# 16-head attentions on eight cores: head strips filled by DMAs, and key chunks weighed in pairs

### Which function is being tuned?

```python
def _L0_attn_ref(x, Wq, Wk, Wv, Wo, bo):          # x: (2, 1024, 128), 16 heads of 8
    q, k, v = split_heads(x @ Wq), split_heads(x @ Wk), split_heads(x @ Wv)
    scores = jnp.einsum('bhqd,bhkd->bhqk', q, k)
    scores = jnp.where(causal, scores, -jnp.inf)
    attn = jax.nn.softmax(scores / np.sqrt(HD).astype(np.float32), axis=-1)
    ctx = jnp.einsum('bhqk,bhkd->bhqd', attn, v)
...
def _forward(hs, q_w, q_b, k_w, k_b, v_w, v_b, o_w, o_b, ...):   # 16 heads of 4
    scores = jnp.einsum('bhsk,bhtk->bhst', Q[..., :KPH], K) / math.sqrt(KPH)
    attn = jax.nn.softmax(scores, axis=-1)
    ao = jnp.einsum('bhst,bhtv->bhsv', attn, V)
...
x = _layernorm(x + _L0_attn_ref(x, ...))
x = _layernorm(x + _L0_ffn_ref(x, ...))
x = _layernorm(x + _L1_attn_ref(x, ...))
x = _layernorm(x + _L1_ffn_ref(x, ...))
```

### What does the change do?

Strips by DMAs, pairs of chunks, a ring of four.

The matrices `pick`, the steps `keys` and `queries` and the buffers `kc` are gone. `copy_strips` copies eight rows at a time from `hi` and `lo` into `kpad` and `qp`, with twelve DMAs for a half of the keys of a group and twelve for the same half of its queries. Group 0 is copied by SyncE inside the projection phase, groups 1 to 3 at the head of SyncE's program in the attention phase, ahead of its walk through the steps. `top` takes the queries from `qp` through the identity. Two chunks are taken off the list for weighing at once, after a lag of three, with four buffers of exponentials.

```diff
+def copy_strips(sp, hb, layer, g, x, nq):
+    a = slice(BANK * x, BANK * x + BANK)
+    for j in range(HG):
+        head = slice(HD * (HG * g + j), HD * (HG * g + j) + HD)
+        for n, src in enumerate((hb.hi[0], hb.lo[0], hb.hi[0])):
+            r = 32 * j + HD * (n + 1)
+            sp.dma_start(hb.kpad[r:r + HD, g, j, a].bitcast(F32), src[head, a].bitcast(F32))\
+              .then_inc(hb.s_strip[layer][g][x], 16)
+    if BANK * x < nq:
+        a = slice(BANK * x, min(BANK * x + BANK, nq))
+        for j in range(HG):
+            head = slice(HD * (HG * g + j), HD * (HG * g + j) + HD)
+            for n, src in enumerate((hb.hi[1], hb.hi[1], hb.lo[1])):
+                r = 32 * j + HD * (n + 1)
+                sp.dma_start(hb.qp[r:r + HD, g, a].bitcast(F32), src[head, a].bitcast(F32))\
+                  .then_inc(hb.s_strip[layer][g][x], 16)
...
     with ph.block() as block:                       # project_phase
-        if load:
-            block.sync(load.sync)
-            block.gpsimd(load.gpsimd)
+        @block.sync
+        def _(sp):
+            if load:
+                load.sync(sp)
+                sp.wait_ge(load.s_queries, 1)
+                sp.wait_ge(load.s_planes, 1)
+            for x in range(NB):
+                for n, (kind, a, cols) in enumerate(units):
+                    if kind < 2 and a == BANK * x:
+                        banks.read(sp, banks.place(n))
+                copy_strips(sp, hb, layer, 0, x, nq)
...
@@ attention_steps
-            if len(lagging) > LAG:
-                timed.append((n + done / total, lagging.pop(0)))
-                done += HG * job.width(c)
+            if len(lagging) > LAG + 1:
+                for _ in range(2):
+                    chunk = lagging.pop(0)
+                    timed.append((n + done / total, chunk))
+                    done += HG * jobs[chunk[1]].width(chunk[2])
...
-        for x in job.halves:
-            if (job.g, x) not in made:
-                made.add((job.g, x))
-                timed.append((n - 2 + KEYS_AT + 0.1 * x, ("keys", job.g, x)))
-        timed.append((n - 2 + KEYS_AT + 0.25, ("queries", n, 0)))
...
-RING, OUTPUTS = 3, 4
+RING, OUTPUTS = 4, 4
...
@@ attention_phase
         @block.sync
         def _(sp):
+            for g in range(1, G):
+                if clear:
+                    sp.wait_ge(s_clear, g)
+                    for j in range(HG):
+                        r = slice(32 * j + MROW, 32 * j + MROW + 1)
+                        sp.dma_start(kpad[r, g, j, :].bitcast(F32), kpad[r, 0, j, :].bitcast(F32)).then_inc(hb.s_strip[layer][g][0], 16)
+                for x in range(NB):
+                    copy_strips(sp, hb, layer, g, x, nq)
             for kind, n, i in steps:
...
-                if kind in ("queries", "top"):
+                if kind == "top":
...
-                    pe.matmul(w[:, 0:job.qw], hb.pick[:, 2, job.g], hb.hi[1][:, a], start=True, stop=False)
-                    last_pass = pe.matmul(w[:, 0:job.qw], hb.pick[:, 3, job.g], hb.lo[1][:, a], start=False,
-                                          stop=kind == "queries")
+                    pe.matmul(w[:, 0:job.qw], K.identr[:], qp[:, job.g, job.q0:job.q0 + job.qw], start=True, stop=False)
...
                     if i == 0:
-                        banks.read(pe, work["queries", n, 0])
-                        for y in job.halves:
-                            pe.wait_ge(s_kd[keys_no[job.g, y]], HG if keys_no[job.g, y] < DIRECT else 16 * HG)
+                        for y in sorted({job.q0 // BANK, *job.halves}):
+                            ones = 16 * HG if clear and job.g and not y else 0
+                            pe.wait_ge(hb.s_strip[layer][job.g][y], strips_copied(y, nq) + ones)
```

More of the change, by code:

```diff
@@ L160, in __init__ @@
         self.pack = sb("pack_sb", [P, 32])
-        self.rows = sb("rows_sb", [P, HG])
-        self.onerow = sb("onerow_sb", [P, HG + 1])
         self.hi = [sb(f"{x}hi", [P, S], F32R) for x in "kq"]
         self.lo = [sb(f"{x}lo", [P, S], F32R) for x in "kq"]
-        self.pick = sb("pick", [P, 4, G, P], F32R)
+        self.s_strip = [[[nc.alloc_semaphore(name=f"strips{layer}_{g}_{x}") for x in range(NB)] for g in range(G)]
+                        for layer in range(2)]
         self.kpad = sb("kpad", [P, G, HG, S], F32R)
@@ L171, in __init__, with strips_copied @@
         self.ctc = sb("ctc", [P, S])
+def copy_strips(sp, hb, layer, g, x, nq):
[14 more added lines that the diff above has]
+                  .then_inc(hb.s_strip[layer][g][x], 16)
+def strips_copied(x, nq):
+    return 16 * (6 if BANK * x < nq else 3) * HG
 class Load:
@@ L186, in place @@
         self.s_t, self.s_xt = ph.sem("transposed"), ph.sem("transposes_out")
+        self.s_planes, self.s_queries = ph.sem("first_planes_cleared"), ph.sem("queries_cleared")
     def sync(self, sp):
@@ L196, in sync @@
         sp.dma_start(self.mf[:], t["mask"]).then_inc(self.s_m, 16)
-        small = [(hb.onerow[:], t["onerow"]), (hb.rows[:], t["rows"]), (hb.sums[:], t["sums"]), (hb.pack[:], t["pack"])]
-        for dst, src in small:
+        for dst, src in [(hb.sums[:], t["sums"]), (hb.pack[:], t["pack"])]:
             sp.dma_start(dst, src).then_inc(self.s_small, 16)
-        sp.wait_ge(self.s_small, 16 * len(small))
     def gpsimd(self, pool):
+        pool.memset(self.hb.qp[:].bitcast(F32), 0.0).then_inc(self.s_queries, 1)
         pool.memset(self.hb.v[:], 0.0).then_inc(self.s_zero, 1)
@@ L205, in gpsimd @@
         pool.memset(self.hb.v[:].rearrange("p c g (j r) -> p (c g j) r", r=32)[:, :, ONE:ONE + 1], 1.0)
-        t, rounded = self.t, [(self.hb.pick, "pick"), (self.K.identr, "ident"), (self.hb.sel, "sel")]
+        t, rounded = self.t, [(self.K.identr, "ident"), (self.hb.sel, "sel")]
+        pool.wait_ge(self.s_planes, 1)
+        for j in range(HG):
+            r = slice(32 * j + MROW, 32 * j + MROW + 1)
+            pool.dma_start(self.hb.kpad[r, 0, j, :], t["ones"]).then_inc(self.s_pick, 16)
         for dst, name in rounded:
@@ L215, in gpsimd @@
         pool.tensor_copy(K.maskq[:, BANK - P:], self.mf[:])
-        pool.wait_ge(self.s_pick, 16 * len(rounded))
+        pool.wait_ge(self.s_pick, 16 * (len(rounded) + HG))
     def vector(self, dve):
@@ L222, in vector @@
         dve.memset(hb.rr[:].bitcast(F32), 0.0)
+        dve.memset(hb.kpad[:, 0].bitcast(F32), 0.0).then_inc(self.s_planes, 1)
         for n in range(NB):
@@ L260, in project_phase, with _ @@
     with ph.block() as block:
-        if load:
-            block.sync(load.sync)
-            block.gpsimd(load.gpsimd)
+        @block.sync
[9 more added lines that the diff above has]
+                copy_strips(sp, hb, layer, 0, x, nq)
+            if load:
+                sp.wait_ge(load.s_small, 32)
+        @block.gpsimd
+        def _(pool):
+            if load:
+                load.gpsimd(pool)
+            else:
+                for j in range(HG):
+                    pool.memset(hb.qp[32 * j + MROW:32 * j + MROW + 1, :, 0:nq].bitcast(F32), 0.0)
         @block.tensor
@@ L356, in attention_steps @@
 def attention_steps(jobs, late):
-    timed, made, last = [], set(), len(jobs) - 1
+    timed, last = [], len(jobs) - 1
     lagging = []
@@ L370, in attention_steps @@
             lagging.append(("weigh", n, c))
-            if len(lagging) > LAG:
-                timed.append((n + done / total, lagging.pop(0)))
-                done += HG * job.width(c)
-                if n and c == LAG - 1:
-                    timed.append((n + done / total, ("out", n - 1, 0)))
+            if len(lagging) > LAG + 1:
[3 more added lines that the diff above has]
+                    done += HG * jobs[chunk[1]].width(chunk[2])
+                    if chunk[1] < n and chunk[2] == jobs[chunk[1]].chunks[-1]:
+                        timed.append((n + done / total, ("out", n - 1, 0)))
     timed += [(last + 1.1, weigh) for weigh in lagging] + [(last + 1.5, ("out", last, 0))]
@@ L392, in attention_steps, with attention_phase @@
     return [s for _, s in sorted(timed, key=lambda x: x[0])]
-MAX_FROM, MAX_TO, TOP_AT, KEYS_AT, RECIPROCAL_AT, INVERSE_AT = -0.3, 0.7, 0.8, 0.0, 0.1, 2.6
+MAX_FROM, MAX_TO, TOP_AT, RECIPROCAL_AT, INVERSE_AT = -0.3, 0.7, 0.8, 0.1, 2.6
 LAG = 2
-WORK_STEPS = ("max", "top", "keys", "queries", "inverse", "sums", "spread", "pack")
+WORK_STEPS = ("max", "top", "inverse", "sums", "spread", "pack")
 WORK, TILES = 4, 3
-RING, OUTPUTS = 3, 4
-def attention_phase(nc, K, hb, tag, jobs, scale, late, ahead=(), clear=False):
+RING, OUTPUTS = 4, 4
+def attention_phase(nc, K, hb, tag, layer, jobs, scale, late, ahead=(), clear=False):
     ph = Phase(nc, tag)
@@ L406, in attention_phase @@
     widest = max(job.qw for job in jobs)
-    kc = [ph.sb(f"kc{i}", [P, BANK], F32R) for i in range(2)]
     pr = [ph.sb(f"pr{i}", [P, HG, widest]) for i in range(RING)]
@@ L432, in attention_phase @@
     chunk_no = {s[1:]: n for n, s in enumerate(s for s in steps if s[0] == "weigh")}
```

(48 more changed lines are left out.)

### Where does the old version spend its time?

One profiled execution on the slowest core, in us unless ns is written; L12 is line 12 of the kernel. 1 busy time (PEld: TensorE's weight loads), 2 busy tenths in 40 slices (PEclk: granted clock), 3 DMA queues, 4 the chain that ended last, 5 costly groups with the idle time before them and its releaser, 6 DMA issues. The chain is left out here.

```text
span 472.7 us, 7398 instructions; the slowest of 8 cores (459.6 to 472.7 us)
## 1 busy us (share of the span) xinstructions
PE 412.0 (87%) x2493; PEld 255.2 (54%) x2493; DVE 281.8 (60%) x736; ACT 244.7 (52%) x473; POOL 92.5 (20%) x136
## 2 busy tenths in 40 slices
PE   5889999999999888867899995986898998997892
PEld 2445555555545644444566563953564554544892
DVE  2389986868437601438777701636678779673533
ACT  1516466766776552344466784548284243323453
POOL 5361001111114221200000001304001366510000
PEclk9899999999999998698899997788589599999798
DMA  6111120100000000001205200962525000000000
GB/s 164 21 24 44 28 61 24 26 6 5 7 7 3 10 6 1 0 1 28 49 23 148 77 5 4 299 197 44 134 44 134 1 1 1 1 1 1 1 1 11
DMA packets 25721, 19.45 MB, mean 41 GB/s; under 512 B 11380, under 2 KB 22452, under 8 KB 25300
## 3 DMA queue, kind: packets, MB, share of 16 engines
q1 hardware_dynamic: 25252, 17.81, 15.0%
q0 software_dynamic: 432, 1.18, 0.9%
HBM read 11.75 MB, written 1.18 MB: 27 GB/s over the span
## 5 line engine op out<-in xcount | busy, mean ns | idle before, releaser
L546 ACT ACTIVATE attn_pr<-psum 128x512 f32<-128x512 f32 (+1 forms) x216 | 112.6, 586 | 51.7 <-PE psum L677 51.3
L605 DVE TENSOR_REDUCE attn_mx<-psum 128x1 f32<-128x512 f32 x128 | 82.6, 685 | 18.4 <-PE psum L665 17.9
L665 PE MATMUL psum<-kpad,qp 128*128 128x512 f32 (+3 forms) x256 | 87.7, 397 | 6.0 <-DMA kpad<-attn_kc 2.4
L677 PE MATMUL psum<-qp,kpad 128*128 128x256 f32 (+3 forms) x320 | 80.8, 340 | 1.8 <-ACT attn_pr L546 1.3
L601 DVE CUSTOM_DVE_ANT_0 psum<-psum,maskq_sb 128x128 f32<-128x128 f32 (+3 forms) x128 | 59.2, 520 | 29.6 <-PE psum L665 29.3
L665 PEld LDWEIGHTS psum<-kpad,qp 128*128 128x128 f32 x256 | 44.3, 191 | 46.5 <-issue 28.7
L677 PEld LDWEIGHTS psum<-qp,kpad 128*128 128x128 f32 x320 | 53.7, 194 | 24.3 <-ACT attn_pr L546 14.2
L690 PE MATMUL psum<-attn_pr,v 128*32 128x256 f32 (+3 forms) x640 | 62.3, 462 | 0.4 <-POOL attn_pr L503 0.2
L503 POOL TENSOR_SCALAR_AFFINE_SELECT attn_pr<-attn_pr 128x512 f32<-128x512 f32 x32 | 20.4, 636 | 85.9 <-ACT attn_pr L546 85.9
L1282 ACT ACTIVATE attn_p<-psum 128x512 f32<-128x512 f32 (+3 forms) x40 | 17.9, 468 | 32.7 <-PE psum L1392 32.6
L510 POOL TENSOR_TENSOR attn_ct<-attn_oe,attn_inv 128x512 f32<-128x512 f32 (+1 forms) x7 | 7.9, 1122 | 124.1 <-ACT attn_inv L563 124.1
(11 more groups left out here) (184 smaller groups left out, 624.5 us busy)
## 6 DMA issues: line engine op xcount, KB each, us to landing
ex_w<-in_w SPq DMA_DIRECT2D x44, 128.0 KB, 3.2
kpad<-attn_kc SPq DMA_DIRECT2D x52, 64.0 KB, 2.0
pick<-in_pick POOLq DMA_DIRECT2D x1, 1024.0 KB
attn_qa<-attn_qa SPq DMA_DIRECT2D x2, 512.0 KB, 4.1
attn_kb<-attn_ka SPq DMA_DIRECT2D x2, 512.0 KB, 4.5
attn_values<-attn_vs SPq DMA_DIRECT2D x2, 512.0 KB, 3.8
ex_w<-attn_values SPq DMA_DIRECT2D x2, 512.0 KB
ex_w<-in_x SPq DMA_DIRECT2D x2, 256.0 KB, 4.4
```

The costliest lines, as they stand in the source:

```text
L546: act.activation(pr[chunk_no[n, c] % RING][:, j:j + heads, a:a + w], tiles[at % TILES][:, 0:heads * w].rearrange("p (j q) -> p j q", q=w), ...
L605: last_read = dve.reduce_max(dst, w[:, 0:heads * keys].rearrange("p (j k) -> p j k", j=heads), AX.X, negate=True)
L665: last = pe.matmul(w[:, keys * h:keys * h + keys], qp[:, job.g, q:q + P], kpad[:, job.g, j + h, BANK * x:BANK * x + keys], start=True, sto ...
L677: last = pe.matmul(tiles[at % TILES][:, job.at(c, h)], kpad[:, job.g, j + h, P * c:P * c + P], qp[:, job.g, job.q0 + a:job.q0 + job.qw], s ...
```

### How fast was the old version?

| | |
|---|---|
| time, median of 3 runs | 474.25 us (469.84 to 475.78) |
| span of the profiled execution (slowest core) | 472.7 us |
| spans of the eight cores in it | 459.6 to 472.7 us |
| busy: PE / PEld / DVE / ACT / POOL | 412.0 / 255.2 / 281.8 / 244.7 / 92.5 us |
| first projection, then causal attention | to 19 us, then to about 181 us |
| second projection, then second attention | 206 to 211 us, then to about 290 us |
| PE busy in the stretch 60 to 85 us | 24.89 of 25 us |
| DMAs `kpad<-attn_kc`, both attentions | 52 issues, 590 ns median on SyncE's queue |

### Faster or slower?

New time over old: 1.270, so slower.

| | before | after |
|---|---|---|
| time, median | 473.48 us (469.84 to 475.78, 4 runs) | 601.06 us (599.56 to 601.96, 4 runs) |
| ratio | | 1.270 (95% interval 1.264 to 1.275) |
| spans of the eight cores, profiled execution | 459.6 to 472.7 us | 595.5 to 599.1 us |

The changed kernel is slower by 27%.

What follows compares the result with a forecast made beforehand. SyncE's issuing of small strip DMAs was taken as the bound: 474 us before, plus 74 in the first attention and 56 in the second, gives 604 us, or 597 with issues at 0.67 us; predicted 600 us, between 570 and 628.

Steps and rivals of the forecast that it cites:

- the prediction's sum: Whole kernel: 474 us before, plus 74 in the first attention and 56 in the second, 604 us; 600 us taken.
- The price of an issue: SyncE's queue: a strip DMA costs as much issue time as a context DMA, 2.74/4, about 0.69 us.
- The stretches between the waits: TensorE after each attention's wait: 3 us shorter after the first inverse step, 1 us in the second attention, for matmuls gone.
- That the size of a transfer doesn't matter: SyncE's strip DMAs in both attentions: all counted at one issue price, about 0.69 us.
- The phase boundary: End of the first projection phase: waits for group 0's 48 issues, 33 us more, so the attention opens near 49 us.
- what ends the waiting: First inverse step on TensorE: waits for SyncE's reciprocals, until 167 us against 90.7; in the second attention 325 against 268.0.
- the 7 us of small issues and 3 us for the reciprocals: Causal attention, after strips issued at 157 us: 14 small issues and the reciprocals' trip put the inverse step at 167 us.
- The gain: TensorE in both attentions: 68 selection matmuls gone, 28 in the second, at 0.2 to 0.3 us, worth some 14 us.
- the pairs: Weighing chunks two at a time: saves little, since one or two maxima fall between a pair's two weighings.
- The strongest other way: SyncE issues small DMAs several times faster and stays ahead of TensorE: 463 us; chance of over 2% faster 0.02.

### Why the prediction's sum was right, and where two of its steps missed

- **The main cause.** The kernel went from 473.5 to 601.1 us because one queue, SyncE's, had to issue 348 small DMAs one after another (336 of strips and 12 of ones), each taking 0.667 us from start to start (0.625 us and a gap of 0.04 to 0.05), while TensorE waited for them in eight places for 134.7 us. It was shown from both sides: with strips of twice the width where there are two halves, so 144 DMAs fewer for the same bytes, the kernel took 510.1 us; with 28 strip DMAs, most of the strips left out and everything else kept, it took 464.3 us.
- **The price of an issue** was taken from a transfer of the same shape in the trace of the kernel before: four context DMAs of eight rows in 2.74 us, so 0.69 us each. Measured: 0.667 us. The first attention's last strip was forecast to be issued by 157 us and was by 156.3; the second attention's queue, forecast to finish its strips at 310 us of the old time plus 74, so 384, finished at 380.1. The stretches between the waits, forecast 3 and 1 us shorter for the matmuls gone, were 5.3 us (first inverse step to the second projection's queries) and 2.1 us (second attention's inverse step to the end) shorter.
- **That the size of a transfer doesn't matter** was assumed: one price was used for strips of 8 and of 16 KB. Both took 0.624 to 0.625 us to issue at the median, and so did DMAs of 32 KB.
- **The phase boundary.** The forecast had the causal attention open near 49 us instead of 19.5, for the first projection phase can't end before its 48 issues. TensorE's first matmul came at 47.9 us. But this is not a second cause: with those strips moved into the attention phase the boundary's wait of 30.9 us was gone and the kernel still took 601.5 us (one run).
- **The step that failed: what ends the waiting.** The prediction let TensorE wait at the first inverse step, the matmul that spreads the reciprocal denominators (copied to it by SyncE) over the rows of their heads, in both attentions. TensorE never waited there. In the causal attention it was VectorE that stood at the reciprocal of job 0 for 23.8 us, for the denominators which SyncE issued behind its last strip, and TensorE waited behind it for PSUM banks with unread maxima. The inverse step came at 168.7 us against the forecast 167 only because both ways hang on the same end of the strips. In the second attention the last wait was for the strips of group 3 (until 381.7 us); the reciprocals, issued at 389.9 us, were there before TensorE came to the inverse step at 396.5 us, forecast at 399. So the agreement of the sum is in this part luck: the 7 us of small issues and 3 us for the reciprocals did not hold TensorE up, and the sum came out right since each of the real ends lies a few us behind the last strip. Whether TensorE would have come further with the denominators issued ahead of the last strips wasn't tried.
- **The gain.** The 68 selection matmuls were put at 14 us, at 0.2 to 0.3 us each; the two starts in the rows that it cites lie 0.31 us apart, which would make 21 us, and in the rest of that attention 0.23 to 0.34 us. With nearly all strip DMAs left out, the kernel is 2.1% (interval 1.6 to 2.6%) below the kernel before, about 10 us, with the cost of the pairing in it; with chunks weighed one at a time too, it is 3.5% below (2.6 to 4.4%), about 17 us. So the 14 us lie within what was measured. In the changed kernel nothing of it is to be seen: PE's busy time is 411.8 us against 412.0. TensorE was granted a mean clock of 0.75 from 48 to 170 us, between waits of 11 to 21 us, where the kernel before had 1.00 (the level of 2.4 GHz) from 36 to 160 us, and a maximum's matmul took 437 ns on the mean against 397.
- **The second step that missed: the pairs.** The prediction let pairing save little. That one or two maxima would fall between the two weighings was right for most: pairing brought 80 weighings from 76 separate runs to 69 in TensorE's program, not to 40. But with 28 strip DMAs the kernel took 462.5 to 465.6 us with pairs and 455.6 and 459.4 us without, in the executions behind the ratios to the kernel before of 0.979 (0.974 to 0.984) and 0.965 (0.956 to 0.974), and on every core the causal attention ended later with pairs (185.5 to 187.3 us against 180.7 to 184.4). So pairing, with the longer lag that goes with it, cost some 6 us there, on few executions (four against two); the 192 matmuls of the scores in that attention were busy for 61.1 to 61.3 us with pairs and 56.3 to 56.6 us without. Why they were is not shown, nor what pairing costs in the changed kernel itself, where the queue sets the time.
- **The strongest other way**, several times cheaper issues and 463 us, was priced rightly: take the issues away and 464 us is what is left. It failed on the price of an issue.

The Trainium skill, in "DMA: Bandwidth & Descriptors", section "Issuing engines are not separate DMA queues", says that to start DMAs from several engines saves only the sequencers' time for initiating them, usually small beside the DMA itself. In this trace it isn't small: 348 times 0.667 us are 232 us of one queue, while the DMA engines were busy for 0.08 to 0.10 of the stretches from 50 to 150 us. Issuing half of the strips from another engine wasn't tried.

### What carries over to other kernels?

Before work moves from a compute engine to DMAs, multiply their number by the time of one issue on the queue that has to issue them (0.667 us here, for 16 and for 32 KB alike) and set it beside the time in which the consumers need them: 204 issues, 136 us, against a last block of keys that the kernel before had issued by 86 us. Fewer and wider DMAs were worth more here than a better place for them (91 us for 144 DMAs fewer, nothing for moving 84 of them out of the projection phases), and a queue that also serves the steps of a pipeline should not have a long block at its head: the small transfers behind it stop engines for which they are meant (VectorE, 23.8 us), while the strips are issued. Steps that are sorted by a time are put together only if nothing else is sorted in between; count the runs in the program order, and time the pairing by itself: here it cost about 6 us.

### What did the runs show of the hardware that was not expected?

An issue on SyncE's queue took 0.624 to 0.625 us at the median for DMAs of 8 KB, 16 KB and 32 KB between SBUF and SBUF, all of eight rows, and 0.590 us for those of 64 KB and 32 rows in the kernel before: in these sizes neither bytes nor rows raise it. Loads of small tables from HBM had 0.43 us.
